# Two layer norms moved behind their products, linear attention's squares on ScalarE, the first two routings merged, and all five orders rewritten

## The chip, the cores and the metric

One core of a Trainium2 chip runs the whole program. The metric is device microseconds of one launch, as the median of several runs; smaller is better. The program issues its instructions to five engines that run in parallel: TensorE (matmuls and transposes, PE in the profile; its weight loads are PEld), VectorE (DVE), ScalarE (ACT), GpSimd (POOL) and SyncE (SP), which here only starts transfers. Every dependence between engines, and nearly every one within an engine, is a semaphore wait written in the kernel.

## What is computed

The input x is (4, 256, 128), a batch of 4 sequences with 256 tokens of 128 features, in fp32, and ctx is a context of the same shape. Four residual blocks follow one another:

```python
x = x + tanh(g_xattn[0]) * attention(layernorm(x), ctx, ctx, adj, mask)   # 16 heads of 8, bias adj, mask, softmax
x = x + tanh(g_ffn[0])   * moe(layernorm(x))         # 16 experts of 32 in 4 groups, 4 chosen, and a shared one of 256
x = x + tanh(g_xattn[1]) * linear_attention(layernorm(x), ctx)            # 8 heads of 64
x = x + tanh(g_ffn[1])   * tanh(layernorm(x) @ W1 @ W2 @ W3 + bias)
```

with, for the two blocks that the change touches most,

```python
# linear_attention: q = LN(x @ Wq) * g + b;  q = softmax over each head's 64 features * 8
#                   k = softmax over the tokens;  ctx = k^T v  per head
#                   out = LN(q @ ctx) * g' + b';  return out @ Wout
# moe routing: scores = sigmoid(x @ R);  2 best of 4 groups (by their two best scores);  4 best experts in these
#              w = scores of the chosen / their sum
def layernorm(x): return (x - mean(x)) / sqrt(var(x) + 1e-5)
```

## The kernel before

Tokens lie on the 128 partitions in 8 tiles, two per batch (C = 2), and everything stays in SBUF. The work is cut into small named steps with their batch number: `x2.1` is step x2 of batch 1. Each engine's steps stand in a string written out by hand (`PE_ORDER`, `DVE_ORDER`, `ACT_ORDER`, `POOL_ORDER`, `SP_ORDER`, lines 58 to 122), and each engine runs its string strictly from left to right. A number behind `@` in `PE_ORDER` is the PSUM bank that the step fills; a step that takes a bank waits until the step before it in that bank is drained. A wait for another step is worked out from that step's place in its own string (`done_at`, `filled_at`, `drained_at`), so a string can be rearranged without touching the functions.

The stages, and the names that are used further on:

- **Start.** `ldctx`, `ldwkq`, `ldwvo`, `ldx` and others load from HBM. `kproj`, `qproj`, `vproj` project for the first attention; `kh`/`ks` and `qh`/`qs` split keys and queries into three bf16 parts, which SP and ACT copy by DMA into `kst` and `qst` (`kst.n.p`, `qst.n.p`; n is a chunk: batch 0, batch 1, batches 2 and 3). `k1`, `kmax`, `kexp`, `ktp`, `kEn`, `kctx`, `ctx`, `ctxt`, `cbd` prepare the keys of linear attention, which depend on ctx alone. `msr` clears most of `qst` on ScalarE. `adjm.b` (POOL, L556) or `adjmv.b` (DVE, L914) makes the additive mask of batch b after `maskld.b`; `adjT`, `addld`, `mneg.b`, `maskTld.b` and `maskrow.b` make and move the transposed one.
- **Attention.** For each of 64 heads of batches, `S.i` (L1328, two heads at a time) makes the scores, `mx.i` (DVE, L1000) takes the row maxima with two instructions of 128x256, `mtp.g`, `mrow.g` and `mdma.g` bring eight heads' maxima into `qst`, `T.j` (L1342) makes the transposed scores with mask and maximum in them, `exp.j` exponentiates on ScalarE and `V.n` multiplies by the values; `ev`, `otp`, `norm`, `atp`, `attnT`, `aproj` and `x1.b` (DVE, L1029) end the block.
- **Experts.** `x1.b` ends with bn_stats and bn_aggr (`ln_stats`, L903). `pw.1.b` (POOL, L516) makes the reciprocal deviation and the shift, `apa.1.b` (ACT, L754) applies them, `tp.1.b` transposes and `xT.1.b` copies out. `logit.b`, `elog.b`, `rg.n` and `re.n` (DVE, L1039 and L1071) route, `ws.n` (POOL) splits the weights in three bf16 parts, `wtp.b`, `combT.b`, `comb.b.r`, `cm.b.r` spread them over the experts; `gu.b.n`, `th.b.n`, `hid.b.n` are gate and up of six chunks, `down.b` the way back, and `x2.b` (DVE, L1119) adds to x and takes the statistics of the next norm. n of `rg`, `re` and `ws` numbers `ROUTES` (L33), four routings of one batch each.
- **Linear attention.** The same chain with n = 2: `pw.2.b`, `apa.2.b`, `tp.2.b`, `xT.2.b`, then `q.b.r` and `gram.b`, `qvar.b` and `qr.b` for the variance of the projected row without reading the whole of it, `z.b.r`, `zs.b.r`, `qe.b.r`, `etp.b.r`, `qET.b.r`, the products `oa.b.r` and `ob.b.r`, `on.b.r` (DVE, L1163), which divides by the softmax sums and takes the mean and variance of 512 features, `or.b` (POOL), `ntp.b.r`, `onT.b.r`, `proj.b`, `x3.b` (DVE, L1183).
- **Last block.** `pw.3.b`, `apa.3.b`, `tp.3.b`, `xT.3.b`, `ffn.b` (L1499) with the three matrices multiplied together beforehand (`fa12`, `w3`) and the bias added by a matmul of its own (`fbp`, L605, prepares its operand), `fh.b` (tanh), `x4.b`, `store.b`.

The string of VectorE runs in batch order with the steps of several batches mixed; the end of it is `... z.3.1 on.2.0 on.2.1 on.3.0 on.3.1 x4.0 x3.1 x3.2 x3.3 x4.1 x4.2 x4.3`. SP's string begins `ldctx.0 ldidb.0 ldwkq.0 ldctx.1 ldw1.0 ldctx.2 ones.0 ldadj.0 maskTld.0 ldadjT.0 kst.0.0 maskTld.1 kst.0.2 kst.0.1 kst.1.0 qst.0.0 kst.1.2 ldct.0 kst.2.1 addld.0 maskrow.1 ldwvo.0 maskld.0 ...`.

## Time and profile before

| | us |
|---|---|
| median of 3 runs | 199.26 (198.62 to 200.23) |
| the profiled execution | 197.83 |
| its span, from the first to the last instruction | 196.0 |
| TensorE busy in the span | 171.7 |
| VectorE busy | 157.9 |
| ScalarE busy | 107.4 |
| GpSimd busy | 87.8 |

The profiled execution's own time is 1.8 us more than its span. The mean clock granted to TensorE over the span is 0.98 of the full one. The 16 DMA engines are busy mostly in the first 60 us and hardly afterwards. Engines' names in the rows are PE, PEld, DVE, ACT, POOL and SPq (SP's queue of DMA issues). L12 is line 12 of the kernel; a helper's line such as L1214 (all transposes) or L710 (all plain copies out of PSUM by ScalarE) stands for several steps.

### The profile page before, as it was taken

The page shows a single profiled execution, that of the slowest core. Times are in us where ns is not written, and L with a number is a line of the kernel's source. Part 1 is how long each engine was busy: PE and PEld are TensorE (multiplying, and loading weights), DVE is VectorE, ACT ScalarE, POOL GpSimd, SP SyncE. Part 2 cuts the span into 40 slices and gives each one's busy share as a digit, 9 for nine tenths or more (in the row PEclk, how much of TensorE's full clock was granted, in tenths as well). Part 3 has the DMA queues.
Part 4 walks back from the last instruction along what each step waited for, and adds up shares of the span by engine and source line. Part 5 has one row for each costly group of instructions (what it writes and reads, how often), then busy time and mean ns, then how long its engine had stood idle before and what let it go on. Part 6 is the DMA issues. An engine that isn't in the chain of part 4 may idle for free.

```text
span 196.0 us, 5043 instructions
## 1 busy us (share of the span) xinstructions
PE 171.7 (88%) x1528; PEld 114.4 (58%) x1528; DVE 157.9 (81%) x650; ACT 107.4 (55%) x263; POOL 87.8 (45%) x159
## 2 busy tenths in 40 slices
PE   0996358999999989999999999999999899999842
PEld 0443157434444344365486578887885696889731
DVE  3397955999996998489879258999989999999931
ACT  3346947912749628866936955325334457157272
POOL 8869950076976870200111204017134666372460
PEclk9999958999999999999999999999999999999998
DMA  5893998746781000000000000000000000000002
GB/s 144 257 269 91 228 205 231 223 129 201 231 263 53 6 1 3 27 8 1 3 1 0 3 5 0 0 3 2 2 0 3 0 0 0 3 3 0 30 0 80
DMA packets 13182, 13.28 MB, mean 68 GB/s; under 512 B 1988, under 2 KB 10596, under 8 KB 13156
## 3 DMA queue, kind: packets, MB, share of 16 engines
q1 hardware_dynamic: 11860, 12.00, 22.3%
q10 hardware_dynamic: 1296, 0.96, 1.6%
q8 instruction: 13, 0.21, 0.4%
q14 instruction: 13, 0.11, 0.2%
HBM read 7.94 MB, written 0.52 MB: 43 GB/s over the span
## 4 chain that ended last, share of the span: by engine, by line
PE 36%; DVE 23%; issue 12%; POOL 11%; DMA 9%; SPq 5%; ACT 3%; POOLq 0%; DVEq 0%; ACTq 0%
PE bank L1324 5%; PE bank L1418 4%; PE bank L1383 4%; PE bank L1214 4%; PE bank L1419 4%; DMA rows_in<-in_rows 3%; DVE on L1175 3%; SPq L443 3%; DVE ostat L1180 3%; PE bank L1445 3%; PE bank L1319 3%; DVE v L1157 3%; DMA wvo<-in_wvo 2%; POOL mask L562 2%; DVE unread L1012 2%
## 5 line engine op out<-in xcount | busy, mean ns | idle before, releaser
L1012 DVE CUSTOM_DVE_ANT_0 unread<-bank,adjm 128x256 bf16<-128x256 f32 x128 | 45.2, 420 | 4.7 <-PE bank L1314 4.5
L811 ACT ACTIVATE et<-bank 128x512 f32<-128x512 f32 x64 | 33.6, 618 | 4.3 <-PE bank L1319 2.5
L851 ACT ACTIVATE kEn<-bank 128x256 f32<-128x256 f32 x24 | 9.2, 383 | 20.3 <-PE bank L1419 19.3
L1324 PE MATMUL bank<-adds,identb 128*32 128x512 bf16 x256 | 19.1, 383 | 0.1
L1383 PE MATMUL bank<-et,vaug 128*32 128x256 f32 x256 | 16.4, 383 | 0.2
L1418 PE MATMUL bank<-xnT,w_gate 128*128 128x256 f32 x48 | 14.7, 387 | 0.2 <-DVE kEn L1111 0.2
L664 POOL CAST wparts<-wts 128x32 bf16<-128x32 f32 x4 | 0.8, 211 | 30.8 <-DVE wts L1088 30.8
L582 POOL TENSOR_SCALAR maskneg<-maskT 128x512 bf16<-128x512 int32 x4 | 7.8, 1944 | 15.2 <-DMA adds<-maskneg 13.4
L1419 PE MATMUL bank<-xnT,w_up 128*128 128x256 f32 x48 | 14.3, 379 | 0.0
L757 ACT ACTIVATE xn<-x,shift,rstd 128x128 f32<-128x128 f32 x24 | 10.6, 496 | 5.7 <-POOL shift L528 5.7
L1314 PE MATMUL bank<-kst,qst 64*128 64x256 bf16 x128 | 11.3, 272 | 1.2 <-DVE mxw L1012 1.0
L710 ACT COPY outT<-bank 128x256 f32<-128x256 f32 x16 | 6.3, 395 | 10.1 <-PE bank L1383 9.9
L520 POOL TENSOR_SCALAR negm<-mv 128x2 f32<-128x2 f32 (+1 forms) x15 | 3.6, 239 | 18.2 <-DVE mv L908 17.7
L526 POOL TENSOR_TENSOR rstd<-vare,half_neg 128x2 f32<-128x2 f32 (+1 forms) x15 | 11.1, 743 | 1.2
L1319 PE MATMUL bank<-qst,kst 64*128 64x256 bf16 x128 | 11.0, 272 | 0.8 <-DVE mxw L1012 0.3
L710 ACT COPY v<-bank 128x512 f32<-128x512 f32 x12 | 6.9, 578 | 8.6 <-PE bank L1308 5.4
L1445 PE MATMUL bank<-w_down,kEn 128*128 128x128 f32 x96 | 11.5, 277 | 0.0
L1445 PEld LDWEIGHTS bank<-w_down,kEn 128*128 128x128 f32 x96 | 11.0, 192 | 0.6 <-issue 0.5
L1383 PEld LDWEIGHTS bank<-et,vaug 128*32 128x32 f32 x256 | 7.4, 109 | 6.2 <-issue 2.0
L1111 DVE TENSOR_TENSOR kEn<-kEn,bank 128x256 f32<-128x256 f32 x24 | 10.1, 421 | 0.8
L1012 DVE DVE_READ_ACCUMULATOR2_ANT mxw<- 128x1 f32 x128 | 10.7, 83 | 0.0
L679 POOL TENSOR_TENSOR v<-v,zmx 128x512 f32<-128x512 f32 x8 | 8.4, 1045 | 4.9 <-DVE zmx L1161 4.9
(197 smaller groups left out, 423.2 us busy)
## 6 DMA issues: line engine op xcount, KB each, us to landing
maskT<-in_maskT SPq DMA_DIRECT2D x4, 256.0 KB, 5.3
mask<-in_mask SPq DMA_DIRECT2D x4, 256.0 KB, 4.8
l_in<-in_l SPq DMA_DIRECT2D x4, 256.0 KB, 4.8
kst<-kparts SPq DMA_DIRECT2D x12, 64.0 KB, 4.1
kst<-kparts SPq DMA_DIRECT2D x6, 128.0 KB, 3.3
adds<-adjparts SPq DMA_DIRECT2D x6, 128.0 KB, 4.0
qst<-qparts SPq DMA_DIRECT2D x6, 128.0 KB, 2.3
qst<-qparts SPq DMA_DIRECT2D x9, 64.0 KB, 2.4
```

The source lines that it names most:

```text
L526: ins = nc.gpsimd.tensor_tensor(rstd[:, ts], vare[:, ts], half_neg[:, 0:ts.stop - ts.start], ALU.pow)
L710: drain(nc.scalar.copy(dst, src), name, *at)
L757: last = nc.scalar.activation(xn[:, t, :], x[:, t, :], ACT.Identity, bias=shift[:, t:t + 1], scale=rstd[:, t:t + 1])
L811: drain(nc.scalar.activation(et[:, j % (2 * SH), :, :].rearrange("p c s -> p (c s)"), bank_of("T", j)[:, :], ACT.Exp), "T", j)
L1012: last = nc.vector.tensor_tensor_reduce(out=unread[:, i % 2, qc, :], in0=bank[:, qc * S:(qc + 1) * S], in1=adjm[:, b % 2, qc, :], scale=1. ...
L1314: return mm(bank_of("S", i)[:, qc * S:(qc + 1) * S], qst[p0:p0 + ROWS, s, b * S + qc * P:b * S + (qc + 1) * P], kst[p0:p0 + ROWS, s, toks( ...
L1319: return mm(bank_of("T", j)[:, kc * S:(kc + 1) * S], kst[p0:p0 + ROWS, s, b * S + kc * P:b * S + (kc + 1) * P], qst[p0:p0 + ROWS, s, toks( ...
L1324: last = mm(bank_of("T", j)[32 * r:32 * r + 32, :], identb[:, P:P + 32], adds[:, b % 2, r, :], start=first, stop=not first)
L1383: last = mm(bank[32 * k:32 * k + 32, 0:S], vaug[:, b * C + kc, h * AW:h * AW + 32], et[:, (n * SH + k) % (2 * SH), kc, :], start=(kc == 0) ...
L1418: mm(bank[:, 0:S], w_gate[:, c, :], xnT[:, toks(b)], start=True, stop=True)
L1419: fill(mm(bank[:, S:2 * S], w_up[:, c, :], xnT[:, toks(b)], start=True, stop=True), "gu", b, n)
L1445: last = mm(bank[:, r * E:(r + 1) * E], hid[:, c, r * P:(r + 1) * P], w_down[:, c, :], start=(n == 0), stop=(n == HC - 1))
```

## The change

- **Norms behind products.** `tp` of n = 2 and 3 transposes x itself, as soon as `down` or `proj` has been added to it; `apa.2`, `apa.3` and the shift of those norms are gone. The mean is taken out of the weights: the columns of W1 of the last block are centred (`fwc`, DVE), and the query weights are centred over the input features too (`wcm` on TensorE, `wcs` on VectorE, between `wqc` and `wqg`). The query's row scale comes back through `qr`, where the variance of the row enters a new term `qvx`; the last block's comes back in `fs`, a new VectorE step of two instructions per batch on the `ffn` bank that multiplies by the reciprocal deviation and adds the bias. So the bias matmul and `fbp` are gone. `x2` and `x3` no longer take statistics; `x2s` and `x3s` do that and stand behind them in the string. `pw.2.b` is gone, `pw.3.b` keeps two of its four instructions and sets the end of its step at the power.
- **Squares.** `on` no longer runs bn_stats and bn_aggr. Its two products also accumulate their sums, one small instruction makes minus the mean (`onm`), and a new ScalarE step `osq` squares the 512 features with that bias and accumulates; `or` works on the sum of squares.
- **Routing.** `ROUTES` has three entries: batches 0 and 1 together, 2, 3.
- **Orders.** All five strings and the banks are different throughout. In SP's, `ldwkq` is first, `ldadjT` and `ldadj` are 6th and 7th, `ldwvo` 8th, `ldw1.1` 9th; `adjm.0` is on POOL in place of `adjmv.0` on DVE; `wmean`, `bw`, `wcm`, `wcs` and `fwc` are among the heads of the attention.

```diff
-ROUTES = [(0, 1), (1, 2), (2, 3), (3, 4)]
+ROUTES = [(0, 2), (2, 3), (3, 4)]
 PE_ORDER = """
+kproj.0@0 kproj.1@1 k1.0@2 tp.0.0@3 qproj.0@4 vproj.0@5 k1.2@6 k1.3@7 vproj.1@0 tp.0.1@3 ktp.0@1 k1.1@2 kproj.2@4
+k1.5@0 k1.4@5 k1.6@2 ktp.1@6 ktp.2@3 qproj.1@6 k1.7@7 ktp.3@4 S.0@3 S.1@5 ktp.4@6 ktp.5@0 S.2@3 S.3@4 S.4@5 S.5@2
+ktp.6@3 S.6@1 S.7@4 S.8@6 S.9@5 kctx.1@3 S.10@2 S.11@1 tp.0.2@4 mtp.0@6 S.12@5 S.13@0 S.14@2 S.15@3 kctx.0@1 qproj.2@4
+ctx.0@6 mtp.1@5 ktp.7@0 S.16@7 S.17@2 S.18@3 S.19@1 ctx.1@5 kctx.3@6 kctx.2@0 ctx.3@4 T.0@5 T.1@6 ctx.2@7 T.2@2 T.3@3
...
+T.61@7 T.62@2 T.63@5 V.13@0 V.14@6 wtp.1@1 wtp.0@0 aproj.2@4 wqt@6 comb.0.0@0 comb.0.1@7 gu.1.1@2 gu.1.2@5 down.0@4
...
+oa.3.1@6 ob.3.1@5 ntp.3.0@1 tp.3.1@2 proj.2@0 ffn.1@4 ntp.3.1@3 tp.3.2@2 proj.3@5 ffn.2@6 tp.3.3@1 ffn.3@7
 DVE_ORDER = """
+msq st.0 ks.0 ks.1 st.1 kmax.0 qs.0 st.2 kmax.2 vb.1 vb.0 kmax.1 kmax.3 kmax.5 kmax.4 kmax.6 ks.2 qs.1 kmax.7 mx.0
...
+norm.1 mx.50 mx.51 mx.52 mx.53 mx.54 mx.55 mx.56 mx.57 mx.58 mx.59 mx.60 mx.61 x1.1 norm.2 hid.0.0 mx.62 hid.0.1 mx.63
+hid.0.2 hid.0.3 hid.0.4 hid.0.5 rg.0 re.0 x1.2 cm.0.0 cm.0.1 x2.0 x2s.0 hid.1.0 hid.1.1 hid.1.2 hid.1.3 cm.1.0 norm.3
...
+z.1.1 x2.3 x2s.3 z.2.0 z.2.1 on.0.1 on.0.0 qvar.3 on.1.1 z.3.0 on.1.0 z.3.1 x3.0 on.2.0 on.2.1 x3s.0 on.3.0 x3.1
+on.3.1 fs.0 x3s.1 x3.2 x3s.2 x4.0 fs.1 x3.3 x3s.3 x4.1 fs.2 fs.3 x4.2 x4.3
 ACT_ORDER = """
+ldx.0 ldcols.0 ldid.0 warm ldx.1 kh.0 ldx.2 kh.1 ldrows.0 xn0.0 xT.0.0 qh.0 kexp.0 xn0.1 qst.0.2 qst.0.1 msr kexp.1
+kexp.2 kh.2 xT.0.1 kEn.1 kexp.3 qh.1 kEn.2 tg kexp.4 kexp.5 kEn.3 kexp.6 kEn.0 kEn.4 kEn.6 ek0 xn0.2 thalf kEn.5 kc.1
...
 POOL_ORDER = """
+msh ms0.0 ms0.1 ms1 lnb msz pw.0.0 wqs adjT.0 adjT.1 adjT.2 pw.0.1 ms2 pw.0.2 adjm.0 mneg.0 mneg.1 adjm.1 tgbo xb1.0
...
 SP_ORDER = """
+ldwkq.0 ldctx.0 ldctx.1 ldw1.0 ldctx.2 ldadjT.0 ldadj.0 ldwvo.0 ldw1.1 ldidb.0 kst.0.0 ldct.1 ldct.0 kst.1.1 qst.0.0
+kst.1.2 kst.0.2 maskld.1 kst.0.1 kst.1.0 maskTld.1 maskld.0 ones.1 ones.0 maskTld.0 addld.0 kst.2.0 qst.1.0 ldmoe.4
+ldmoe.5 ldl1.3 ldmoe.1 ldffn.1 qst.1.1 maskrow.1 kst.2.1 kst.2.2 maskld.2 qst.1.2 maskrow.0 ldmoe.7 ldmoe.2 mdma.0
...
             def pw(n, b):
                 ins = nc.gpsimd.tensor_tensor(rstd[:, ts], vare[:, ts], half_neg[:, 0:ts.stop - ts.start], ALU.pow)
+                if n == 3:
+                    end(ins, "pw")
...
             def xb2(b):
-                pool.wait_ge(*done_at("ap", 2, b))
+                pool.wait_ge(*filled_at("tp", 2, b))
+                pool.wait_ge(*drained_at("gram", b))
...
             def qr_(b):
+                pool.wait_ge(*done_at("x2", b))
+                link(nc.gpsimd.tensor_scalar(qvx[:, ts], mv[:, ts, 1], EPS, EPS, ALU.add, ALU.mult))
                 pool.wait_ge(*drained_at("gram", b))
-                end(nc.gpsimd.tensor_tensor(qrstd[:, ts], qvar[:, ts], half_neg[:, 0:C], ALU.pow), "qr")
+                link(nc.gpsimd.tensor_tensor(qvx[:, ts], qvx[:, ts], qvar[:, ts], ALU.add))
+                end(nc.gpsimd.tensor_tensor(qrstd[:, ts], qvx[:, ts], half_neg[:, 0:C], ALU.pow), "qr")
...
+            def osq_(b, r):
+                t = C * b + r
+                act.wait_ge(*done_at("on", b, r))
+                end(nc.scalar.activation(osq_out[:, r, :], on[:, r, :], ACT.Square, bias=onm[:, t:t + 1],
+                                         accum_out=osq[:, t:t + 1]), "osq")
...
             def fh_(b):
-                act.wait_ge(*filled_at("ffn", b))
+                act.wait_ge(*done_at("fs", b))
...
+            def wcs():
+                dve.wait_ge(*filled_at("wcm"))
+                drain(nc.vector.scalar_tensor_tensor(wq_c, bank_of("wcm")[:, :], -float(I1 // E), wq_c, ALU.mult, ALU.add), "wcm")
+            def fwc():
+                loaded(dve, "ffn")
+                link(nc.vector.reduce_sum(fw_mean[:, :], fw_T, AX.X))
+                link(nc.vector.tensor_scalar(fw_mean[:, :], fw_mean[:, :], 1.0 / E, None, ALU.mult))
+                end(nc.vector.tensor_scalar(fw_T, fw_T, fw_mean[:, :], None, ALU.subtract), "fwc")
+            def fs(b):
+                dve.wait_ge(*filled_at("ffn", b))
+                dve.wait_ge(*done_at("pw", 3, b))
+                for r in range(C):
+                    of_tile = bank_of("ffn", b)[:, r * E:(r + 1) * E]
+                    last = nc.vector.scalar_tensor_tensor(of_tile, of_tile, rstd[:, C * b + r:C * b + r + 1], fb_row,
+                                                          ALU.mult, ALU.add)
+                end(last, "fs")
...
             def on_(b, r):
+                if b:
+                    dve.wait_ge(*done_at("osq", b - 1, r))
...
-                    drain(nc.vector.tensor_tensor(
-                        on[:, r, q * 256:(q + 1) * 256].rearrange("p (h e) -> p h e", h=4), ob[:, :, 0:D1],
-                        osum[:, r, 4 * q:4 * q + 4].unsqueeze(2).to_broadcast([P, 4, D1]), ALU.mult), name, b, r)
+                    drain(nc.vector.tensor_tensor_reduce(
+                        out=on[:, r, q * 256:(q + 1) * 256].rearrange("p (h e) -> p h e", h=4), in0=ob[:, :, 0:D1],
+                        in1=osum[:, r, 4 * q:4 * q + 4].unsqueeze(2).to_broadcast([P, 4, D1]), scale=1.0, scalar=0.0,
+                        op0=ALU.mult, op1=ALU.add, accum_out=ohs[:, t, q:q + 1]), name, b, r)
...
-                link(nc.vector.bn_stats(ostat[:, t, :], on[:, r, :]))
-                end(nc.vector.bn_aggr(omv[:, t, :], ostat[:, t, :]), "on")
+                end(nc.vector.scalar_tensor_tensor(onm[:, t:t + 1], ohs[:, t, 0:1], ohs[:, t, 1:2], per_i1[:, :], ALU.add, ALU.mult),
+                    "on")
...
             def tp(n, b):
+                    pe.wait_ge(*drained_at("down" if n == 2 else "proj", b))
+                    transposes([x[:, C * b + r, :] for r in range(C)], "tp", n, b)
...
             def ffn(b):
-                mm(bank[:, 0:C * E], thirds[:, :], fbparts[:, :, :].rearrange("p r e -> p (r e)"), start=True, stop=False)
```

## Rows read from the trace of the kernel before

**Rows 1.** Stretches: us, busy PE, PEld, DVE, ACT, POOL, clock, DMA share
```profile
0.00:32.19 32.19, 19.81 (x67) 12.11 (x68) 20.20 (x52) 17.90 (x45) 23.23 (x43) 0.89 0.78 196
32.19:49.74 17.55, 16.52 (x130) 8.12 (x130) 17.32 (x89) 8.35 (x23) 7.39 (x6) 1.00 0.66 200
49.74:111.78 62.04, 60.18 (x795) 30.86 (x794) 50.79 (x259) 43.03 (x101) 24.03 (x39) 1.00 0.15 45
111.78:182.25 70.47, 68.42 (x497) 58.12 (x494) 63.15 (x229) 32.38 (x81) 27.77 (x58) 1.00 0.01 2
182.25:196.00 13.75, 6.81 (x50) 5.22 (x48) 6.41 (x24) 5.76 (x14) 5.40 (x14) 0.96 0.11 38
```

**Rows 2.** Order of time on TensorE: down.3, etp.1.0 (start us, us, what)
```profile
155.16 2.84 PE L1445 MATMUL bank<-w_down,kEn 128*128 128x128 f32 x24
157.83 0.60 PE L1214 MATMUL bank<-ident,v 128*128 128x128 f32 x4
```

**Rows 3.** Order of time on VectorE: rg.1's first instruction; x2.0, behind re.1
```profile
114.53 0.35 DVE L1049 RECIPROCAL score<-elog 128x32 f32<-128x32 f32 x1 [5.29 <-ACT elog L839]
...
118.81 0.48 DVE L1123 SCALAR_TENSOR_TENSOR x<-bank,tg_half,x 128x256 f32<-128x256 f32 x1
```

**Rows 4.** Stretch from wvo's arrival to S.0, TensorE: us, busy, clock
```profile
26.83:32.19 5.36, 5.36 (x29) 0.60 0.80 162
```

**Rows 5.** Order of time on TensorE at the start: vproj.1
```profile
26.83 2.08 PE L1254 MATMUL bank<-wvo,ctxT 128*128 128x128 f32 x8 [3.33 <-DMA wvo<-in_wvo]
```

**Rows 6.** Order of time on SP, DVE, POOL; DMA group: KB, us
```profile
23.27 0.45 SPq L465 DMA_DIRECT2D mask<-in_mask  x1
...
mask<-in_mask SPq DMA_DIRECT2D x4, 256.0 KB, 4.8
...
32.61 0.42 DVE L1012 CUSTOM_DVE_ANT_0 unread<-bank,adjm 128x256 bf16<-128x256 f32 x1
...
48.13 0.42 DVE L1012 CUSTOM_DVE_ANT_0 unread<-bank,adjm 128x256 bf16<-128x256 f32 x1
...
48.47 0.42 DVE L1012 CUSTOM_DVE_ANT_0 unread<-bank,adjm 128x256 bf16<-128x256 f32 x1
...
42.61 1.93 POOL L562 TENSOR_SCALAR mask<-mask 128x512 f32<-128x512 int32 x1
44.62 1.27 POOL L563 TENSOR_TENSOR adjm<-mask,adj 128x512 bf16<-128x512 f32 x1
```

**Rows 7.** Groups by line and shape: busy us, mean ns, idle before
```profile
L863 ACT ACTIVATE v<-v 128x512 f32<-128x512 f32 x8 | 5.1, 632 | 6.3 <-POOL v L679 6.3
...
L781 ACT ACTIVATION_READ_ACCUMULATOR kE<-bank,kmx 128x1 f32 x16 | 3.3, 205 | 0.0
...
L1504 PE MATMUL bank<-fbparts,thirds 96*128 96x256 bf16 x4 | 1.1, 270 | 1.5 <-issue 1.0 <-ACT xnT L710 0.5
...
L714 ACT ACT_TABLE_LOAD x1 | 1.3, 1283 | 2.1 <-issue 2.1
```

**Rows 8.** Order of time on VectorE: one on step, the next's start
```profile
177.31 0.23 DVE L1171 RECIPROCAL osum<-bank 128x4 f32<-128x4 f32 x2
...
178.44 0.69 DVE L1180 BATCH_NORM_STATS2 ostat<-on 128x6 f32<-128x512 f32 x1
...
179.16 0.18 DVE L1181 BATCH_NORM_AGGREGATE omv<-ostat 128x2 f32<-128x6 f32 x1
179.26 0.23 DVE L1171 RECIPROCAL osum<-bank 128x4 f32<-128x4 f32 x2
```

**Rows 9.** Order of time in the tail, all engines
```profile
184.86 0.58 DVE L1189 SCALAR_TENSOR_TENSOR x<-bank,orstd,x 128x128 f32<-128x128 f32 x2
...
186.16 0.58 DVE L1189 SCALAR_TENSOR_TENSOR x<-bank,orstd,x 128x128 f32<-128x128 f32 x2
...
190.36 0.88 ACT L757 ACTIVATE xn<-x,shift,rstd 128x128 f32<-128x128 f32 x2 [0.17 <-POOL shift L528]
...
193.41 0.48 DVE L1198 SCALAR_TENSOR_TENSOR x<-fh,tg,x 128x256 f32<-128x256 f32 x1 [1.39 <-ACT fh L880]
```

168 lines of the change are left out of this document (77 added, 91 removed).

## The prediction

> **What bounds the kernel now.** I read the busy time of each engine by stretch first. The cuts are the first score product S.0 (32.19), the first transposed score T.0 (49.74), the last T (111.78) and the end of the last `on` product (182.25) [rows 1]. TensorE is idle for 12.4 us before S.0, 1.0 us up to T.0, 1.9 us up to the last T, 2.1 us up to 182.25 and 6.9 us in the tail. That is 24.3 us, and 171.7 us of work. A busy TensorE could still be a stretched one, so I looked at the pace in its order of time: 24 matmuls of `down` start at 155.16 and the next group starts at 157.83, 111 ns each with no gap between groups [rows 2]. I therefore read TensorE as full from S.0 to 182. VectorE is nearly as full: 63.2 of 70.5 us in the fourth stretch [rows 1], and 5.3 of its idle there is one wait, at 114.53 [rows 3]; behind it, it runs almost without a break. So a saving on VectorE alone is worth only what TensorE waits for it, and a saving of latency counts where both drain: the start and the tail.
>
> **The start.** TensorE stands from about 23.5 to 26.83 for `wvo`, which SP issues late, and then works to 32.19 at a granted clock of 0.60 [rows 4, 5]. At the upper level (2.4 GHz) those 5.4 us would hold 0.60 x 5.4 = 3.2 us of work, so the lower level costs 2.1 us there. VectorE's first `mx` is at 32.61 [rows 6].
>
> **The change, part by part.**
>
> *Order of the start.* `ldwvo` moves from about the 31st DMA of SP to the 8th, so both `vproj` come before `ktp.0`, and I expect neither the 3.3 us wait nor the low clock behind it. The next gate is mx.0, and it needs three things. (i) VectorE has the same list before mx.0 as now, less `adjmv`: 20.2 us [rows 1] less 1.1, of which some 1.7 lie before the first key projection is there at about 6.8. That ends at 24.2 without waits; with the waits for `x2`, for `vproj` and for ScalarE, where the long `msr`, three `kexp` and `kh.2` stand ahead of `qh.1`, I put `qs.1` and `kmax.7` near 28 (they could end anywhere from 25 to 31). (ii) The mask: `maskld.0` has about 29 DMAs ahead of it on SP. Ten plain loads at 0.45 us (this one's own issue takes that) and 19 others at about 0.6 us, from 0.7, give 17, plus 2 of waits for `ks.1` and `qh.0` give 19, against 23.27 now; it lands in 4.8 us [rows 6]. (iii) `adjm.0` is now POOL's, at 1.93 + 1.27 us [rows 6], so it is ready at 19 + 4.8 + 3.3 = 27.1. So mx.0 is at about 28.2, 4.4 us earlier. Behind it the saving shrinks, because VectorE takes 0.70 us for each `mx` and TensorE has only 8.4 us of work up to S.15 against 16 x 0.70 = 11.2 us: 2.7 us idle where now it is 1.0. T.0 comes at 27.7 + 16.5 + 2.7 = 46.9 against 49.74, less 0.5 us for the two S it no longer has ahead. **Start: -2.3 us**, nearly all of it the clock (2.1).
>
> What queues behind new waits there: SP now stands at `maskrow.1` for POOL's `mneg.1`, fourth behind `adjm.0` (27.1 + 2 x 1.93 = 31.0, the same operation and shape as adjm's first), and behind it wait `qst.1.2`, which S.16 needs at 39, and `mdma.0`, which T.0 needs at 47. Ten issues at 0.6 end at 37. It is covered by 2 us for S.16.
>
> *TensorE's work.* The bias product of `ffn` goes: 4 x 0.27 us [rows 7]. The new `wcm` (128x512 fp32) is eight times 128 columns, 0.9 us by the pace of `down` [rows 2]. `fbp` leaves POOL, where it lay beside other work. Sum: **0**.
>
> *Routing of batches 0 and 1 together.* One pass of `rg` and `re` takes from 114.53 to 118.81, 4.3 us, on 128x32 tiles where most of each 0.2 us is fixed [rows 3]. Four passes become three. The merged one does twice the elements and four `max`/`match_replace` pairs where there were two; I add 1.1 us. VectorE saves 3.2 us, POOL's `ws` one pass of 1.1. What it delays: comb.0 needs `ws.0`, which needs logit.1. From S.63 TensorE has about 20 us up to wtp.0 (five `gu`, 16 T, three V); VectorE and POOL need 14.5 + 1.5 us for `x1.1` to `ws.0`. It is hidden by 4 us; with that cover gone each us late is a us of TensorE.
>
> *Squares on ScalarE.* An `on` step of now takes 1.95 us, from 177.31 to 179.26, of which bn_stats and bn_aggr are 0.82 [rows 8]. The accumulating products have no row for this shape; by `mx`, the same operation at 128x256, the pair costs 0.70 us [rows 6] against the 0.8 to 0.9 that two products with their wait take now; if the broadcast operand is dearer, the pair costs at most 0.2 more. The mean costs one small instruction, 0.18 by bn_aggr [rows 8]. I take 1.25 us: -0.7 x 8 = -5.6 us of VectorE, from -4 to -5.6. ScalarE gets 8 x (0.63 + 0.21) us of squares [rows 7] and loses eight `apa` of 0.88 [rows 9]; it is busy 32.4 of 70.5 us in that stretch [rows 1].
>
> *Norms behind products.* x2 and x3 go straight to `tp`. Now stands between: statistics, four POOL instructions, two on ScalarE. The variance comes back in `qvx` (POOL, +0.45 us per batch, beside work) and in `fs`: two 128x128 instructions from PSUM, priced by x3's pair at 0.6 us per batch [rows 9], **+2.4 us of VectorE**, all in the tail. `fwc` (0.6) and `wcs` (0.75) go among the `mx`, where VectorE has 11.2 us idle in the third stretch [rows 1].
>
> *Middle.* Counted from x1.2 on by start-to-start times, VectorE now has 68.7 us (18 `hid` 14.2, 8 `z` 11.1, 8 `on` 10.0, two routing passes 8.6, the rest x, cm, fs and small steps) and TensorE 67.2 us (17 `gu` 14.7, `down` 10.7, `proj` 7.2, `oa` and `ob` 7.1, `q` 6.9, the rest transposes and small products), both estimates: they stay equal within 2 us, so what VectorE saves turns into little. **0**, from -2 (all waits of the fourth stretch gone) to +2.
>
> *Tail.* Now x3.3 ends at 186.8 and x4.3 at 193.9: 7.1 us, paced by POOL's three `pw` in a row and then ScalarE [rows 9]. New, tp, xT and ffn follow x3.3 at once, and x3s.3 and pw.3.3 lie beside them, so VectorE's own list is the longest. From on.3.1's end VectorE has thirteen steps (fs.0 to x4.3): four fs at 0.65, three x3s at 0.7 and two x3 at 0.6 (an x3 with its statistics is 1.30, from 184.86 to 186.16 [rows 9]), four x4 at 0.48, in all 7.8 us, and 2.1 us for the store: 9.9 instead of 13.75 us [rows 1]. Only 3.8 instead of 6.8 us of TensorE's work is left there, however; it has to be done before. **Tail: -3.85 + 3.0 = -0.85 us.** With the slack that this leaves in stages three and four I count another -0.3.
>
> Sum: -2.3 - 0.85 - 0.3 = **-3.4 us**: span 192.6. The profiled execution took 197.83 us with a span of 196.0; the median of the runs is 199.26, so I predict 199.3 - 3.4 = **195.9 us**.
>
> **Rivals.**
>
> A, *TensorE is not the bound*. For it: VectorE is unbroken behind 114.53. Against it: 111 ns a matmul without gaps [rows 2]. Then VectorE's 5.6 + 3.2 us come in full, less 2.4 of `fs`: 6.4 + 2.3 = 8.7, hence 190.6 us. The Trainium skill (Perfetto Trace Analysis, section Identifying the Most-Contended Engine) calls matmul busy time a bad measure of how near TensorE is to its limit and takes the share of weight loads instead. By it, the third stretch has room (PEld 30.9 of 62.0 us [rows 1]) and the fourth little (58.1 of 70.5).
>
> B, *the start gives nothing*: another transfer takes the place of `wvo`, or the clock falls anyway in the waits between 19 and 27. T.0 is then at 49.2 to 50 and 198.2 us remain, or 199.3 if the tail's gain goes too.
>
> C, *slower: the mask is late*. Place: mx.0 behind POOL's adjm.0 behind `maskld.0`. Every us of mx.0 past 28.2 costs one. SP's issues waited for their producers in the kernel before, where the mask was issued at 23.27; if so again, mx.0 is at 31.5 and the time is 199.2. Slower by over 1% needs mx.0 past 33.5, the mask issued past 25.4.
>
> D, *slower: the square needs another table*. A table load takes 1.28 us [rows 7], there is one in the whole kernel, and squares stand between exponentials and tanh some eight times: 16 loads, 20 us on ScalarE, perhaps 10 on the path: 206 us. For it: no square in this trace. Against it: Exp, Tanh, Identity and Copy share one load here. The Trainium skill (ScalarE: Activation LUTs, section Table sets) says cheap functions are in every set, though it does not list the square; by it this falls away.
>
> E, *the change does not do what it says*: the new order, made by hand or planner for other durations, leaves waits of 2 to 8 us in stages three and four: 198 to 204 us.
>
> **How the numbers follow.** Forecast 0.43, A 0.12, B 0.20, C 0.10, D 0.03, E 0.12. The forecast's own range is 193.5 to 197.5 (start +-1.5, middle +-2). The whole: A reaches below 192, C, D and E above 200; with 192.0 to 199.8 about 2 in 10 stay out. One per cent is about what a measurement here can tell from no change, so faster is below 197.3: the forecast nearly whole (0.40), A, a little of B and E: 0.58. Slower, above 201.3: D, 0.04 of C and 0.07 of E: 0.14. Within: 0.28.
>
> **What would show it.** Start: no wait for `wvo`, clock near 1.0 from 10 to 35, mx.0 at 28, T.0 at 47; a first `mx` past 31 proves C or B. Squares: `on` start to start 1.25 us and one table load. Routing: one pass on 128x64 at about 5.4 us, no TensorE wait at wtp. Middle: TensorE idle 4 us or less from T.0 to on.3.1; far less than 67 us of TensorE's work done back to back would prove A. Tail: on.3.1 to the end 10 us. The prediction falls if the middle idles by over 6 us, or if the head of the kernel is not 2 us shorter.

## The result and the profile after

The changed kernel takes **192.81 us** (median of 4 runs, 191.85 to 193.20), the kernel before 199.22 us in the same series; ratio 0.967, 95% interval 0.961 to 0.972. I forecast 195.9 us (192.0 to 199.8). The direction was right, but the gain is 6.4 us where I wrote 3.4. The profiled execution of after took 191.85 us with a span of 189.9, against 197.83 and 196.0 of before: 6.1 us between the spans. Both profiled executions were faster than the median of their kernel, by 1.0 and 1.4 us.

Stretches of after, cut as [rows 1] cuts before, at S.0, T.0, the end of the last T and the end of the last `on` product (us of the stretch, then busy us of PE, PEld, DVE, ACT and POOL, granted clock, DMA share):

```profile
0.00:25.82 25.82, 19.68 (x63) 10.73 (x64) 17.77 (x48) 15.02 (x38) 18.10 (x39) 1.00 0.78 222
25.82:45.62 19.80, 16.91 (x128) 8.40 (x128) 19.20 (x94) 11.57 (x32) 17.37 (x16) 1.00 0.76 203
45.62:109.47 63.85, 61.95 (x806) 33.13 (x806) 50.49 (x260) 42.05 (x100) 18.03 (x22) 1.00 0.17 45
109.47:179.00 69.53, 66.34 (x497) 56.32 (x488) 58.55 (x223) 34.88 (x85) 24.22 (x51) 1.00 0.01 1
179.00:189.90 10.90, 5.54 (x46) 4.90 (x44) 7.11 (x28) 4.07 (x10) 3.71 (x8) 0.96 0.15 50
```

Against [rows 1] the stretches changed by -6.4, +2.3, +1.8, -0.9 and -2.9 us. TensorE is idle 6.1 us before S.0 (12.4 before), then 2.9, 1.9, 3.2 and 5.4. The granted clock before S.0 is 1.00, not 0.89. That column doesn't tell all of the first 14 us: two `vproj` products of after, the same eight matmuls each, took 1.92 and 1.05 us.

```profile
11.32 1.92 PE L1292 MATMUL bank<-wvo,ctxT 128*128 128x128 f32 x8
...
15.73 1.05 PE L1292 MATMUL bank<-wvo,ctxT 128*128 128x128 f32 x8
```

The start of after in order of time: S.0 on TensorE, the issue of mask 0 on SP, then VectorE's `kmax.7`, first `mx` and the wait of TensorE for it (start us, us, what, idle before):

```profile
19.80 0.43 SPq L469 DMA_DIRECT2D mask<-in_mask  x1
...
25.82 0.40 PE L1359 MATMUL bank<-kst,qst 64*128 64x256 bf16 x4
...
26.86 0.69 DVE L939 TENSOR_SCALAR kmx<-kmx,cols_in 128x2 f32<-128x2 f32 x1
27.66 0.42 DVE L1036 CUSTOM_DVE_ANT_0 unread<-bank,adjm 128x256 bf16<-128x256 f32 x1
...
28.50 0.39 PE L1359 MATMUL bank<-kst,qst 64*128 64x256 bf16 x4 [0.99 <-DVE mxw L1036]
```

The mask was issued at 19.8 (forecast 19), mx.0 started at 27.66 (28.2), S.0 at 25.82 (27.7) and T.0 at 45.62 (46.9; [rows 6] and [rows 4] are the same places before).

One `on` step of after on VectorE, and the next one's start, against [rows 8]:

```profile
171.41 0.24 DVE L1200 RECIPROCAL osum<-bank 128x4 f32<-128x4 f32 x2
171.69 0.42 DVE L1204 CUSTOM_DVE_ANT_1 on<-bank,osum 128x256 f32<-128x256 f32 x1
172.04 0.08 DVE L1204 DVE_READ_ACCUMULATOR2_ANT ohs<- 128x1 f32 x1
172.04 0.42 DVE L1204 CUSTOM_DVE_ANT_1 on<-bank,osum 128x256 f32<-128x256 f32 x1
172.38 0.08 DVE L1204 DVE_READ_ACCUMULATOR2_ANT ohs<- 128x1 f32 x1
172.57 0.22 DVE L1210 SCALAR_TENSOR_TENSOR onm<-ohs,per_i 128x1 f32<-128x1 f32 x1
172.77 0.25 DVE L1200 RECIPROCAL osum<-bank 128x4 f32<-128x4 f32 x2
```

1.36 us from start to start (1.30 at 161.8, forecast 1.25) for 1.95 before. There is one table load in the whole of after, so rival D is out.

The tail of after, behind x3.3 (for [rows 9]):

```profile
183.02 0.61 DVE L1219 SCALAR_TENSOR_TENSOR x<-bank,orstd,x 128x128 f32<-128x128 f32 x2 [0.23 <-PE bank L1541]
183.68 0.44 PE L1247 MATMUL bank<-ident,x 128*128 128x128 f32 x2 [0.26 <-DVE x L1219]
184.15 0.37 ACT L707 COPY xnT<-bank 128x256 f32<-128x256 f32 x1 [0.95 <-PE bank L1247]
184.62 0.68 PE L1550 MATMUL bank<-w,xnT 128*128 128x128 f32 x4 [0.51 <-issue]
185.80 0.62 DVE L994 SCALAR_TENSOR_TENSOR bank<-bank,rstd,ffn_in 128x128 f32<-128x128 f32 x2 [0.47 <-POOL rstd L531]
186.33 0.47 DVE L1230 SCALAR_TENSOR_TENSOR x<-fh,tg,x 128x256 f32<-128x256 f32 x1
186.89 0.38 ACT L883 ACTIVATE fh<-bank 128x256 f32<-128x256 f32 x1 [1.15 <-DVE x L1230]
187.31 0.48 DVE L1230 SCALAR_TENSOR_TENSOR x<-fh,tg,x 128x256 f32<-128x256 f32 x1 [0.51 <-ACT fh L883]
```

From the start of x3.3 to the start of x4.3 it is 4.3 us; before it was 7.3. Transpose, copy and product follow x3.3 at once; the chain is then held by GpSimd's `pw.3.3` (fs.3) and by x4.2, for which fh.3 waits.

### The profile page after: what moved, and what is told of

Read it like the earlier page. It is cut to its first block, busy times and chain, and to the rows that moved or that the text cites. A ratio compares the mean times of both kernels' runs of the same rounds, so it can differ in the third digit from the quotient of the medians.

```text
span 189.9 us, 5014 instructions
## 1 busy us (share of the span) xinstructions
PE 170.4 (90%) x1526; PEld 113.5 (60%) x1526; DVE 153.1 (81%) x650; ACT 107.6 (57%) x263; POOL 81.4 (43%) x134
## 4 chain that ended last, share of the span: by engine, by line
PE 43%; DVE 20%; issue 12%; DMA 8%; SPq 7%; POOL 5%; ACT 2%; POOLq 0%; DVEq 0%; ACTq 0%
PE bank L1247 7%; PE bank L1369 5%; PE bank L1428 5%; SPq L447 5%; PE bank L1520 4%; PE bank L1541 4%; DVE kEn L1134 4%; PE bank L1364 3%; DMA l_in<-in_l 3%; DMA w1kv<-in_w1kv 3%; DMA mask<-in_mask 2%; PE bank L1463 2%; PE bank L1464 2%; POOL mask L571 2%; POOL maskneg L591 2%
## 5 line engine op out<-in xcount | busy, mean ns | idle before, releaser
L1369 PE MATMUL bank<-adds,identb 128*32 128x512 bf16 x256 | 18.6, 383 | 0.3 <-DVE mxw L1036 0.3
L658 POOL CAST wparts<-wts 128x32 bf16<-128x32 f32 (+1 forms) x3 | 0.7, 220 | 36.3 <-DVE wts L1112 36.3
L525 POOL TENSOR_SCALAR negm<-mv 128x2 f32<-128x2 f32 (+1 forms) x7 | 1.7, 236 | 31.7 <-DVE mv L912 31.5
L1364 PE MATMUL bank<-qst,kst 64*128 64x256 bf16 x128 | 10.3, 272 | 0.4 <-DVE mxw L1036 0.4
L571 POOL TENSOR_SCALAR mask<-mask 128x512 f32<-128x512 int32 x4 | 7.7, 1934 | 6.8 <-DMA mask<-in_mask 6.2
L1359 PEld LDWEIGHTS bank<-kst,qst 64*128 64x128 bf16 x128 | 4.5, 94 | 10.0 <-issue 5.8
L1280 PE MATMUL bank<-ctxT,w1kv 128*128 128x512 f32 x16 | 9.8, 732 | 0.8 <-DMA w1kv<-in_w1kv 0.5
L1464 PEld LDWEIGHTS bank<-xnT,w_up 128*128 128x128 f32 x48 | 9.1, 190 | 1.2
```

What stands on the lines that cost most here:

```text
L571: link(nc.gpsimd.tensor_scalar(mask[:, b % 2].bitcast(F32), mask[:, b % 2], 0.0, NEG, ALU.is_equal, ALU.mult))
L1359: return mm(bank_of("S", i)[:, qc * S:(qc + 1) * S], qst[p0:p0 + ROWS, s, b * S + qc * P:b * S + (qc + 1) * P], kst[p0:p0 + ROWS, s, toks( ...
L1364: return mm(bank_of("T", j)[:, kc * S:(kc + 1) * S], kst[p0:p0 + ROWS, s, b * S + kc * P:b * S + (kc + 1) * P], qst[p0:p0 + ROWS, s, toks( ...
L1369: last = mm(bank_of("T", j)[32 * r:32 * r + 32, :], identb[:, P:P + 32], adds[:, b % 2, r, :], start=first, stop=not first)
L1464: fill(mm(bank[:, S:2 * S], w_up[:, c, :], xnT[:, toks(b)], start=True, stop=True), "gu", b, n)
```

## The experiments

A run is compared below at five places of its profile, which are cut once more so that all kernels can be cut alike: S.0, the first score product inside T.0, the end of the last one, the start of the last `on` step and the end of the span. "Ratio" is to the kernel before of the same series, with its interval; after itself was run in one series only, at 0.967 (0.961 to 0.972). The places are those of one profiled execution of each kernel; those of a_r4 and b_osq took 1.8 and 1.3 us more than the median of their kernel, that of b_norm 1.7 us less. In the last `on` step of after, of every a_ kernel but a_bn and of b_nobn, b_norm and b_osq2, TensorE's products come so late that its two reciprocals stand apart; the column has the second, up to 0.38 us behind the step's own start.

| kernel | S.0 | T.0 | last T | last on | end | last T to end | ratio |
|---|---|---|---|---|---|---|---|
| before | 32.2 | 50.3 | 111.3 | 181.2 | 196.0 | 84.7 | |
| after | 25.8 | 46.2 | 108.9 | 177.7 | 189.9 | 81.0 | 0.967 (0.961 to 0.972) |
| b_wkq | 31.7 | 49.8 | 110.9 | 180.8 | 196.1 | 85.3 | 1.000 (0.996 to 1.003) |
| b_wvo | 31.8 | 50.1 | 111.1 | 181.0 | 196.6 | 85.5 | 1.000 (0.996 to 1.004) |
| b_start | 27.1 | 47.1 | 111.7 | 181.6 | 197.2 | 85.5 | 1.001 (0.998 to 1.005) |
| b_start2 | 25.6 | 47.4 | 110.9 | 180.8 | 196.2 | 85.3 | 0.996 (0.992 to 1.000) |
| b_start3 | 26.6 | 46.6 | 109.8 | 179.6 | 195.0 | 85.2 | 0.994 (0.990 to 0.999) |
| b_norm | 30.8 | 49.1 | 115.3 | 190.3 | 203.8 | 88.6 | 1.046 (1.039 to 1.053) |
| b_norm2 | 31.2 | 49.3 | 113.0 | 183.6 | 197.0 | 84.0 | 1.006 (1.003 to 1.009) |
| b_osq | 32.7 | 50.9 | 111.9 | 182.3 | 199.4 | 87.5 | 1.009 (1.005 to 1.013) |
| b_osq2 | 31.2 | 49.3 | 110.4 | 181.0 | 197.4 | 87.0 | 1.012 (1.008 to 1.017) |
| b_nobn | 32.3 | 50.4 | 111.4 | 180.6 | 195.3 | 83.9 | 0.992 (0.989 to 0.995) |
| b_nope | 30.8 | 50.5 | 111.5 | 181.4 | 197.0 | 85.5 | 1.002 (0.998 to 1.007) |
| a_bn | 26.3 | 46.6 | 109.8 | 181.4 | 194.4 | 84.6 | 0.992 (0.989 to 0.995) |
| a_pe | 26.0 | 47.3 | 110.0 | 181.8 | 194.0 | 84.0 | 0.984 (0.979 to 0.989) |
| a_dve | 25.2 | 45.9 | 109.9 | 183.9 | 196.1 | 86.2 | 1.000 (0.997 to 1.003) |
| a_r4 | 26.7 | 48.3 | 117.3 | 187.0 | 199.2 | 81.9 | 1.006 (1.001 to 1.010) |
| a_wqm | 26.9 | 46.9 | 112.3 | 180.9 | 193.2 | 80.9 | 0.982 (0.976 to 0.988) |
| a_early | 26.4 | 48.0 | 111.2 | 179.9 | 192.2 | 81.0 | 0.975 (0.969 to 0.981) |
| a_oldstart | 30.5 | 52.1 | 118.1 | 186.8 | 199.1 | 81.0 | 1.015 (1.010 to 1.021) |

The table reads best by its columns. Kernels with the same order up to T.0 differ there by up to 2.4 us from one execution to the next (a_dve 45.9, after 46.2, a_bn 46.6, a_pe 47.3, a_r4 48.3). A good part of this is TensorE's clock. From S.0 to T.0 it was granted at 1.00 in after, a_bn, a_dve, a_wqm, b_start and b_start3, and the stretch is 20.0 to 20.7 us; in a_pe, a_r4, a_early and b_start2 the mean is 0.92, and it is 21.4 to 21.8 us (a_early and b_start2 have an order of their own in part of it). The same four matmuls in after and in a_early, where TensorE had waited 1.35 us just before:

```profile
31.68 1.97 PE L1343 MATMUL bank<-kEn,v 128*128 128x512 f32 x4
...
32.36 3.67 PE L1343 MATMUL bank<-kEn,v 128*128 128x512 f32 x4
```

Why S.0 itself moves (25.2 to 26.9 in the a_ kernels with the new head) was not looked into.

Behind the last T the DMA share is 0.01, and equal orders repeat: 80.9 to 81.0 us in four kernels with the new order, 84.7 to 85.5 in six with the old. **So behind the last T the changed kernel is 3.7 us or more shorter whatever the start did.** Not all of this is gain. TensorE's work there went from 75.7 to 72.4 us, with 1.1 us of bias products left out, and VectorE's from 69.6 to 65.7; ahead of it, between T.0 and the last T, TensorE's grew from 59.2 to 60.9 us and the stretch from 61.0 to 62.8. From T.0 to the end after is 2.0 us shorter, where my forecast had about 1.2.

### The start

b_wkq and b_wvo change one word of SP's order each:

```
- ldctx.0 ldidb.0 ldwkq.0 ...            (b_wkq)
+ ldwkq.0 ldctx.0 ldidb.0 ...
- ldadj.0 maskTld.0 ... maskrow.1 ldwvo.0   (b_wvo)
+ ldadj.0 ldwvo.0 maskTld.0 ... maskrow.1
```

> The kernel before, with one edit: the load of wkq is the first on SP instead of the third. In the kernel before, kproj.0 starts at 5.26, when wkq has landed; in the changed kernel at 4.05, and wkq is first there too. Theory 1 (the head is a chain, every microsecond counts): kproj.0 at 4.0 to 4.3 and the end 1.2 us earlier, about 198.0. Theory 2 (TensorE's wait for wvo at about 23.5 to 26.8 swallows it, since wvo's place on SP is unchanged behind issues that wait for other producers): kproj.0 as early, the wait for wvo longer by 0.5 to 1.2 us, S.0 still at 31.5 to 32.2 and the time 199.0 to 199.4.

kproj.0 started at 4.11 and S.0 only 0.5 us earlier; no gain: theory 2.

> The kernel before, with one edit: the load of wvo is the eighth on SP instead of the 22nd word of its order; TensorE's order is unchanged. My prediction's step: the wait of 3.3 us for wvo goes, and with it the granted clock of 0.60 behind it, worth 2.1 us. Then S.0 starts near 26.8, and mx.0 is next held by the mask (issued at 23.3 plus 0.45, landed at about 28.5) and adjmv.0 on VectorE with vb.1 and vb.0 behind it, so near 31.0 instead of 32.6. T.0 1.6 to 2 us earlier and the time 197.3 to 197.9. Rival: the clock falls anyway, because TensorE then waits longer for mx: S.0 at 27 to 29 but T.0 at 49 or later and the time 199. Second rival: VectorE's list is the gate of T.0 and nothing comes of it.

The wait for `wvo` is gone and nothing comes of it: the time is that of the rivals. TensorE and ScalarE of b_wvo in order of time:

```profile
24.45 0.67 PE L1237 MATMUL bank<-xnT,wkq 128*128 128x256 f32 x2 [3.04 <-issue]
...
21.33 2.75 ACT L724 COPY qst<-zero_col 128x3072 f32<-128x3072 f32 x1 [1.28 <-issue]
23.99 0.37 ACT L710 COPY xnT<-bank 128x256 f32<-128x256 f32 x1
```

A wait of 3.04 us stands at nearly the same place: qproj.1 needs xT.0.1, which is queued on ScalarE behind `msr` (2.75 us). From 24.45 to S.0 the granted clock was 0.60, as in [rows 4]. So the wait that I priced had a second one right under it; the new order removes that too (`msr` runs at 16.3 there). Moving `ldwvo` alone is not enough.

b_start, b_start2 and b_start3 put the changed kernel's head before the old rest, each with the seam mended:

```
 PE_ORDER   = changed up to S.33 (b_start: V.1), then as before
 DVE_ORDER  = changed up to mx.25 (b_start: ctxt.2), then as before
-ctxt.3 ctxt.2 wqm mx.20 ...             (b_start3 only)
+ctxt.3 ctxt.2 mx.20 ... mx.27 wqm mx.28
```

> The kernel before with the changed kernel's order of all five engines up to V.1 (on TensorE), ctxt.2 (VectorE), ev.1 (ScalarE), cbd.2 (GpSimd) and all of SP's; everything behind it in the order before, four routing passes, bn_stats in on, norms ahead of the products. By my prediction's start term the time is 199.3 - 2.3 = 197.0 with T.0 at 46.9. By the trace of the changed kernel the start is worth what T.0 shows there, 45.6 against 49.7: 4.1 us, so 195.2. Rival: the start's gain is given back in the third and fourth stretch, where VectorE is nearly full; then T.0 is near 45.6 and the time is still 197 or more.

> As b_start, but the changed kernel's order is kept further: TensorE up to S.33, VectorE up to mx.25, ScalarE up to ev.3. In b_start T.0 came 3.2 us earlier and the last T 0.4 us later, with a hole of TensorE at 54 to 61, where T.12 stood in a bank whose S was not reduced yet; a seam of mine and not the change. Theory 1: the hole was all that took the gain, so with it gone the last T ends 3 us earlier than in the kernel before (108.3) and the time is 195.0 to 195.6. Theory 2: the third stretch gives the gain back wherever the seam lies, since from S.0 on its pace is set by VectorE's mx and by masks and transfers that come when they came before: last T at 110.5 or later and 197.5 or more.

> As b_start2, with VectorE's wqm at the place it has in the kernel before (behind mx.27) instead of behind ctxt.2. In b_start2 VectorE stood 3.3 us at wqm for the load of w1q, which landed at 52.7, and TensorE then waited about 4 us for mx between 53 and 74; T.0 was 2.9 us earlier than in the kernel before and the last T only 0.4. Theory 1: that wait takes the start's gain; with it gone the last T ends 2 to 3 us earlier than before (108.3 to 109.3) and the time is 195.5 to 196.5. Theory 2: the pace of VectorE's mx list to x1.0 (VectorE was busy 8.0 of 8.0 us at 64 to 72 in both) takes it anyway: last T at 110.5 or later and 197.5 or more.

In all three T.0 comes 2.9 to 3.7 us earlier, and the last T 0.4 us later, 0.4 earlier and 1.5 earlier: b_start went as its rival said, b_start2 as theory 2. b_start3 between T.0 and the last T:

```profile
46.55:109.77 63.22, 59.25 (x790) 30.96 (x790) 49.55 (x253) 41.91 (x99) 22.67 (x36) 1.00 0.17 45
```

and TensorE's two longest waits in it:

```profile
60.45 0.62 PE L1324 MATMUL bank<-adds,identb 128*32 128x512 bf16 x8 [1.51 <-DMA qst<-mrow]
62.15 0.30 PE L1214 MATMUL bank<-ident,mxw 128*128 128x128 f32 x1 [0.55 <-DVE mxw L1012]
```

TensorE is idle 4.0 us in this stretch, 1.9 in the kernel before: it now waits for maxima and the transfer behind them. The measured time falls by 0.6% (1.2 us). So in the old order the head alone is worth about a third of the 3.7 us that it shows at T.0. Both of that run's theories hold in part.

a_oldstart is the other half: old head (up to S.33 and mx.25), new rest.

> The changed kernel with the start of the kernel before: all five engines' orders as in the kernel before up to S.33 (TensorE), mx.25 (VectorE), ev.2 (ScalarE), cbd.1 (GpSimd), and all of SP's; behind that everything as changed. b_start3 was the other half (new start, old rest) and gained 1.0 us at the end of 3.7 us at T.0. Theory 1 (the new rest lets the start's gain through, because its TensorE always has other work while it waits for mx): the old start costs here what it costs at T.0, 3.5 to 4 us: 196.3 to 196.8. Theory 2 (the third stretch swallows any start): 1 to 1.5 us, 193.8 to 194.3, and most of the whole gain is then the new rest.

It is slower than both kernels: 5.9 us later than after at T.0 and 9.2 at the last T. But 2.5 and 2.2 us of that are new waits for maxima at 49 and 63, at my seam, and the granted clock was 0.94 and 0.97 in these two stretches. Neither theory's time came, and it doesn't tell theory 1 from 2; it shows only that the rest behind the last T (81.0 us) is untouched by the head.

a_early and a_wqm try the waits that after's own head shows:

```
- ... kst.0.2 maskld.1 kst.0.1 kst.1.0 maskTld.1 maskld.0   (a_early, SP)
+ ... kst.0.2 maskld.0 kst.0.1 kst.1.0 maskTld.1 maskld.1
- kmax.6 ks.2 qs.1 kmax.7 mx.0 mx.1 mx.2 mx.3               (a_early, DVE)
+ kmax.6 ks.2 qs.1 mx.0 mx.1 mx.2 mx.3 kmax.7
- ctxt.3 ctxt.2 wqm mx.20 ... mx.25 fwc                     (a_wqm, DVE)
+ ctxt.3 ctxt.2 mx.20 ... mx.25 wqm fwc
- cbd.2 wqc mneg.2                                          (a_wqm, GpSimd)
+ cbd.2 mneg.2 wqc
```

> The changed kernel with the loads of mask 0 and mask 1 changed round on SP (issued at 15.3 instead of 19.8) and kmax.7 moved behind mx.3 on VectorE. There mx.0 started at 27.66, held by adjm.0 (27.53) and by VectorE's own kmax.7 (27.55) at once, 1.8 us after S.0. Theory 1: mx.0 starts 1.2 us earlier, at 26.3 to 26.6, TensorE's 2.5 us of waits for mx up to T.0 shrink, and the end comes 0.8 to 1.2 us earlier: 191.6 to 192. Theory 2: the third stretch swallows it, or mask 1's later load takes its place: 192.6 to 193.

mx.0 came at 26.94, 0.53 us after S.0 instead of 1.84, but TensorE's idle time between S.0 and T.0 stayed at 2.7 us (2.9 in after), and the ratio 0.975 doesn't beat 0.967: theory 2 by the measured time. Its profile can't say more, for it is one of those with a clock of 0.92 there, and T.0 came 1.8 us later than in after (48.0).

> The changed kernel with wqm moved on VectorE from behind ctxt.2 to behind mx.25, and on GpSimd mneg.2 ahead of wqc; all else as changed. There VectorE stood 3.3 us for w1q's load at 48 to 51.5, and TensorE waited 1.0 us for mx at 53 to 54.4. Theory 1 (TensorE is full from there to the tail): the end comes 0.5 to 1 us earlier, 191.8 to 192.3. Theory 2 (a wait of VectorE in the third stretch is covered): no change, 192.5 to 193.

Worse than either theory said. `wcm` doesn't wait, but `wmean` behind it does, 2.1 us at 63.3, for GpSimd's `wog`, which stands behind `wqc` and so behind the late `wqm`. After the wait the granted clock was 0.73 and 0.78 (63 to 66, 66 to 70). VectorE's 3.3 us for the load were covered, while a late `wqm` isn't.

### Which engine bounds the fourth stretch

This is the step on which the forecast stood or fell. b_nope and b_nobn take work from one engine of the kernel before, a_pe and a_dve add some to one engine of after. b_nope leaves out three of six chunks of every `down` product, b_nobn the variance in the last norm of linear attention, so their times are those of a kernel with less to do.

```
 for n, c in enumerate(GU):                              (b_nope, in down)
+    if n in (1, 3, 4): continue
-link(nc.vector.bn_stats(ostat[:, t, :], on[:, r, :]))   (b_nobn, in on_)
-end(nc.vector.bn_aggr(omv[:, t, :], ostat[:, t, :]), "on")
+end(nc.vector.memset(omv[:, t, :], 1.0), "on")
-for n, c in enumerate(GU):                              (a_pe, in down)
+for n, c in [*enumerate(GU)] * (2 - r):
+for _ in range(2 if n < 3 else 1):                      (a_dve, in hid_)
     link(nc.vector.scalar_tensor_tensor(sil[:, r, :], ...))
```

> The kernel before without three of the six chunks in every down product (half the experts' share of the output is left out): 48 of 96 matmuls less, 48 x 0.111 = 5.3 us less work for TensorE in the fourth stretch, none less for VectorE. If TensorE is the bound: 4 us or more earlier, 193.5 to 195. If VectorE is: 0 to 1.5 us, 197 to 198.5.

> The kernel before without bn_stats and bn_aggr in the eight on steps: a constant stands for the variance, so the last norm of linear attention's output is left out and VectorE has 8 x 0.72 = 5.8 us less in the last quarter; nothing is given to another engine and no order changes. My forecast's step (TensorE is full there, so the middle gains 0): 197.5 to 199. If VectorE is the bound from x1.1 on (it has no wait at all between 118 and 184 in the kernel before): from the last T to the end 80 to 81.5 us instead of 84.7 to 85.5, and 193.5 to 195.

> The changed kernel with the first half of each down product made twice (12 more matmuls of 128 columns in each of four batches, whose sums are thrown away by the second start): 48 x 0.111 = 5.3 us more work for TensorE, none for anyone else. If TensorE is the bound of the fourth stretch, where it is idle 3.2 of 69.5 us, the time grows by 4.5 to 5.3 us: 197.3 to 198.1. If VectorE is the bound there, part of it hides: 193 to 196.

> The changed kernel with the first of VectorE's two hid instructions made twice for three of the six hid of each batch (12 x about 0.44 = 5.2 us more work for VectorE between 100 and 155, the same values written again), none for anyone else. a_pe, 5.3 us more for TensorE in that stretch, cost 3.0 us behind the last T. If TensorE is the bound and VectorE only follows: 0 to 1.5 us, 192.8 to 194.3. If both are bounds by turns, about as much as a_pe: 195 to 196.5. If VectorE is the bound: 4.5 us or more, 197.3 or later.

The stretch from the last T to the last `on` (columns as above) in the kernel before:

```profile
111.31:181.22 69.91, 67.86 (x492) 57.13 (x493) 62.17 (x226) 32.85 (x83) 27.77 (x58) 1.00 0.01 2
```

in b_nope:

```profile
111.51:181.41 69.90, 64.19 (x444) 51.78 (x444) 62.15 (x225) 32.83 (x83) 27.77 (x58) 1.00 0.01 2
```

in b_nobn:

```profile
111.43:180.59 69.16, 67.61 (x491) 56.94 (x490) 57.31 (x220) 32.87 (x83) 27.73 (x58) 1.00 0.01 2
```

in after:

```profile
108.93:177.65 68.72, 65.53 (x491) 55.26 (x491) 57.34 (x218) 34.54 (x84) 24.61 (x52) 1.00 0.01 1
```

in a_pe:

```profile
109.99:181.75 71.76, 70.23 (x538) 60.78 (x539) 57.76 (x217) 34.14 (x84) 24.52 (x52) 1.00 0.01 2
```

and in a_dve:

```profile
109.91:183.86 73.95, 67.44 (x490) 56.24 (x491) 61.67 (x228) 34.48 (x84) 24.61 (x52) 0.98 0.01 1
```

Forty-eight matmuls less, 3.7 us of TensorE's busy time (67.86 to 64.19), leave the length at 69.90, to 0.01 us: **TensorE does not bound this stretch of the kernel before.** VectorE does, but TensorE stands right under it: without 4.9 us of VectorE's work it is 0.75 us shorter (1.1 by the last step's own start), for VectorE then waits 4.0 us for products. The waits of before between 112 and 182 (engine, line, for whom: us, times, longest):

```profile
DVE score L1049 <- ACT elog L839: 5.3, 1, 5.3
PE bank L1214 <- ACT xn L757: 0.6, 1, 0.6
PE bank L1463 <- DVE kEn L1117: 0.6, 1, 0.6
PE bank L1463 <- ACT onT L710: 0.4, 1, 0.4
PE bank L1418 <- DVE kEn L1111: 0.2, 1, 0.2
```

and the new ones of VectorE in b_nobn:

```profile
DVE osum L1171 <- PE bank L1474: 2.6, 6, 0.8
DVE v L1157 <- PE bank L1462: 0.8, 1, 0.8
DVE w1kv L1142 <- PE bank L1454: 0.6, 1, 0.6
```

VectorE has a single wait there in the kernel before, at the head of the stretch; TensorE has four small ones. In after, 48 matmuls more (4.7 us of TensorE's busy time in this row) cost 3.0 us behind the last T. Twelve instructions more for VectorE (4.3 us of busy time here) cost 5.2: all of it. a_pe came in at 195.4 us and a_dve at 198.1, both where VectorE was to be the bound. b_nope took 198.7 us, no less than the kernel before, as it should if VectorE is the bound; b_nobn took 196.6, between its two theories.

After has this bound only from about 118 on. At the head of the stretch it is VectorE that waits for TensorE, for x1.2 at 112.2 and for x2.0 at 117.9:

```profile
DVE x L1057 <- PE bank L1446: 3.3, 1, 3.3
DVE x L1147 <- PE bank L1490: 3.2, 1, 3.2
```

a_pe lengthens the second of these waits to 4.6 us, which is 1.4 of its 3.0.

### The parts alone and undone

b_osq and b_osq2 put the squares alone into the kernel before, a_bn takes them alone out of after.

```
+osq.0.0 onT.0.0 ... osq.1.1 onT.1.1 qET.2.1 qe.3.0 apa.3.0 ... xT.3.0 osq.2.0 onT.2.0   (b_osq, ACT)
+osq.0.0 onT.0.0 ... osq.1.1 onT.1.1 qET.2.1 qe.3.0 osq.2.0 apa.3.0 qET.3.0 osq.2.1 ...  (b_osq2, ACT)
```

> The kernel before with only the squares moved: on makes its sums in the products and one small instruction for the mean, ScalarE squares, each osq put ahead of its onT in ScalarE's order; nothing else moves. By my prediction: VectorE saves 0.7 us a step, 5.6 us in all, TensorE is the bound, so the middle gains 0 and the time stays at 198 to 199.3. My rival A (TensorE is not the bound): VectorE's saving comes in full, 5.6 us less the drain: 193.0 to 194. In between, if VectorE is the bound only from x2.3 (160) to on.3.1, where the eight on steps stand: 2 to 4 us, 195 to 197.

> As b_osq (the squares alone in the kernel before), with ScalarE's order mended: osq.2.0 ahead of apa.3.0, osq.2.1 behind qET.3.0, osq.3.0 ahead of fh.0. In b_osq on.3.0 had waited 2.1 us and on.3.1 0.6 us for squares queued behind those, and the gain was lost. If VectorE bounds the last quarter, 2.5 to 3.5 us come back against b_osq: 195.5 to 197 here. If not: 198 or more, as in b_osq.

> The changed kernel with only the squares undone: bn_stats and bn_aggr on VectorE in every on step, no osq on ScalarE; all orders as changed. By my prediction the middle doesn't feel it (TensorE is the bound) and only the tail's slack pays: 192.8 to 193.5. If VectorE bounds the stretch of the eight on steps, it costs up to 8 x 0.65 = 5.2 us: 195 to 198.

Alone the squares cost 0.9 and 1.2%; the mended order left one wait for squares of 0.9 us where there had been 2.1 and 0.6, but from the last T to the last `on` it stayed at 70.65 us, with as much work for TensorE as before (67.7 us), a new wait of it for ScalarE's `apa` (1.15 us at 176.7) and 1.7 us of VectorE's for products; and the tail is longer (16.4 us, in part by its clock of 0.78, see below). Both runs are above the time that my forecast gave for the squares alone, and far from rival A's. Undone in after, they cost 2.9 us up to the last `on` and 0.7 us in the tail, 3.6 in all (3.3 and 0.4 by that step's own start):

```profile
109.80:181.44 71.64, 66.68 (x494) 55.50 (x492) 60.73 (x208) 30.09 (x72) 24.59 (x52) 1.00 0.01 1
```

The ratio goes from 0.967 to 0.992. Behind the last T a_bn has as much work for VectorE as the kernel before (69.6 us in both) and 2.1 us less for TensorE, and is as long: 84.6 us for 84.7. The same edit is a loss in one order and 3.6 us in the other.

b_norm and b_norm2 are the norms alone. The diff is that of the change without routing, squares and start; b_norm2 mends two places of mine, `wcm` later and `zs.3.1` ahead of `pw.3.0`.

> The kernel before with only the norms behind the products: x2 and x3 go straight to their transposes, the reciprocal deviations are multiplied in at qvx and fs, fwc, wcm and wcs take the means out of the weights, the bias product goes. Four routing passes, bn_stats in on, the start as before; the last steps (from on.3.0 on) in the changed kernel's order. By my prediction: -0.85 us in the tail and 0 in the middle, 198.1 to 198.6 us, with 10 us from the end of on.3.1 to the end. By the trace of the changed kernel the tail is worth 2.4 to 2.9 us: 196.4 to 196.9. Rival: extra waits in the fourth stretch, since the order there was laid out for apa between x2 and tp.2: 199 or more.

> As b_norm, with two of my orders mended that made TensorE wait there: wcm stands later (it had waited 2.6 us for w1q's chain at 73), and zs.3.1 stands ahead of pw.3.0 on GpSimd (etp.3.1 had waited 4.3 us). By my prediction the norms alone are worth -0.85 to -1.2 us: about 197.5. By the changed kernel's trace the tail gives 2.4 to 2.9 us: 195.5 to 196. Rival: VectorE's 2.4 us of fs and the later qr lengthen the last 25 us before the tail, and it is 199 or more.

Both runs were slower than the kernel before, as the rivals said. The seams cost 7 us in b_norm. In b_norm2 the tail from the last `on` is 13.4 us (14.8 before, 12.25 after), so 1.4 of its 2.5 us come with the norms and the last steps' order. The two other stretches grew by 2.7 us (63.74 for 61.02 from T.0 to the last T, 1.4 of it idle TensorE) and 0.7 us. VectorE has 2.0 us more to do behind the last T than in the kernel before (71.6 for 69.6), which fits a bound on VectorE.

a_r4 splits the merged routing pass in after:

```
-ROUTES = [(0, 2), (2, 3), (3, 4)]
+ROUTES = [(0, 1), (1, 2), (2, 3), (3, 4)]
-... mx.57 mx.58 ...                  -wtp.1@1 wtp.0@0 ... down.0@4 tp.1.2@1
+... mx.57 rg.0 re.0 mx.58 ...        +wtp.0@1 ... down.0@4 wtp.1@1 tp.1.2@1
```

`combT.1` on ScalarE and `ws.0`, `ws.1` on GpSimd are moved to match.

> The changed kernel with four routing passes instead of three: batch 0's own pass stands behind mx.57, batch 1's where the merged one stood; wtp.1 and combT.1 stand behind down.0. By my prediction the merge saves VectorE about one pass of 4.3 us and the time 0, since TensorE is the bound: 192.5 to 193.5 here. Rival: from logit on VectorE is the bound too, then up to 3 to 4 us come back: 195 to 197.

At 199.3 us it is slower than even the rival's range. The extra pass costs more than its 4.3 us: the stretch from T.0 to the last T is 69.0 us for 62.8. TensorE stood 3.7 us at aproj.1, which the profile puts down to maxima queued behind the pass, and then worked at a granted clock of 0.66 from 100 to 105:

```profile
100.77 1.20 PE L1446 MATMUL bank<-wvo,attnT 128*128 128x128 f32 x4 [3.69 <-DVE mxw L1036]
```

VectorE is idle 12.8 us in that stretch of after, yet a pass in the middle of it isn't hidden. Another place could be cheaper; I did not try one.

## Why the prediction was right and wrong

By the cuts of [rows 1], forecast and measured, in us:

| term | forecast | measured |
|---|---|---|
| T.0 (two S fewer ahead of it: 0.5 of it) | -2.8 | -4.1 |
| T.0 to the last `on` product's end | +3.0 moved work, -0.3 slack, +0.5 the two S | +0.9 |
| tail | -3.85 | -2.85 |
| sum | -3.4 | -6.1 |

**Start, mis-sized.** The mask's issue, adjm.0 and mx.0 came within 0.8 us of my list, and the clock stayed up between 15 us and T.0, so rivals B and C are out; E too, with 5.1 us of TensorE's idle time from T.0 to 179 for 3.9. S.0 came at 25.8 and not at 27.7. TensorE was idle 6.1 us ahead of it, where my list left 10.0 (12.4 less 2.4), and was busy for 2 us more there than I assumed (19.7 for 17.7), in part because its groups ran at about half pace up to 14 us, as the two `vproj` above; in the kernel before they did so up to 10.6. 1.2 us of the idle time is kproj.0, which I never priced: `wkq` is first on SP now. I had also given the whole gain of the clock to one wait; b_wvo shows that the wait under it would have brought the clock down again. And it is at T.0 that 4.1 us show: b_start3 carries 1.5 of its 3.7 us to the last T.

**The step that failed: "I therefore read TensorE as full from S.0 to 182".** From it I took both a 0 for what VectorE saves in the middle and a full price of +3.0 us for the work that leaves the tail. The middle came 2.3 us better than that. The 0 is wrong because TensorE was not the bound: b_nope takes 3.7 us of TensorE's work away without any effect on the stretch, and giving the squares back to VectorE (a_bn) lengthens after's by 2.9 us. The +3.0 is wrong in size. The sum of TensorE's work between T.0 and 182 did not grow at all: 60.18 + 68.42 = 128.6 us [rows 1] became 61.95 + 66.34 = 128.3, since the bias products left and only 1.3 us (6.81 to 5.54) left the tail, not 3.0. Counted on TensorE alone, this term is the whole miss of the middle: 3.8 us less work than I had in it, 1.5 us more idle time. What 3.0 us more of TensorE's work would have cost there, no run shows; in after 4.7 us more cost 3.0. Of the two engines that [rows 1] shows nearly full, I took the one whose matmuls stand without gaps [rows 2] although my own count had VectorE's list longer (68.7 for 67.2 us), and passed over the row that points the other way: VectorE has one wait in the fourth stretch [rows 3] and none behind it, while TensorE has four small ones. The 111 ns pace is real; it only says that TensorE works while it works.

Rival A in its strong form (all of VectorE's 5.6 + 3.2 us come in) is wrong as well. b_nobn gives 0.75 (1.1) of 4.9 us up to the last `on`, and 0.8% in all. Two engines bound this stretch within about a microsecond of each other. Taking from either alone, in the old order, gives 0 to 1.1 us (b_nope, b_nobn); adding to either, in the new one, costs 3.0 to 5.2 (a_pe, a_dve). The change takes 4.8 us from VectorE (62.17 to 57.34) and 2.3 from TensorE (67.86 to 65.53) there, and its order fits both. The Trainium skill (Perfetto Trace Analysis, section Identifying the Most-Contended Engine) compares VectorE by its occupancy and TensorE by the share of its weight loads and of its peak arithmetic, and takes the highest. By occupancy and weight loads VectorE comes first in that stretch, 62.2 of 69.9 us against 57.1, and b_nope agrees; I had quoted the rule for TensorE's share alone and given it 0.12.

**Squares.** The step is 1.30 to 1.36 us (1.25), which makes 4.7 to 5.2 us for eight steps where I wrote 5.6, and the table load stayed one. Its worth was read as 0 and is 3.6 us in after's order.

**Routing.** One pass fewer, no wait at `wtp` to speak of; "0" was wrong for the place where a_r4 puts the pass.

**Tail.** 10.9 us instead of the 9.9 that I counted. I added up VectorE's own list (7.8 us); it has four waits in it, one for TensorE (0.23 us), two for GpSimd (0.29, 0.47) and one for ScalarE (0.51). That both the norms and the squares shorten it, b_norm2 (-1.4) and a_bn (+0.7 without them) show.

**Open.** How much of the 3.7 us behind the last T belongs to the edits and how much to the new order can't be told apart: the norms and the squares alone, in the old order, give a loss, and the new order without the squares (a_bn) is no shorter there than the old. What comes of the norms undone in the new order was not tried. The routing pass in the old order, and the new order without any of the edits, weren't tried either. Of the 4.1 us at T.0 the old rest kept 1.5 up to its last T; what the new rest keeps, a_oldstart doesn't tell.

## What to carry to other kernels

Where two engines are both nearly full, look at who waits for whom before choosing the bound: the engine without waits is the first to suspect, and the test is to take work from each alone. Here, where they were within a microsecond, single edits measured as nothing or as a loss, while one of them undone in the full change cost 2.5%; so an edit that fails alone is not yet refuted. Behind a wait that you remove, read what else the waiting step needs and when that comes.

## What the runs showed of the hardware

The granted clock of TensorE fell in the tail too. Two groups of `ffn` matmuls in b_nope, the same instructions, 1.7 us apart:

```profile
187.86 0.44 PE L1214 MATMUL bank<-ident,xn 128*128 128x128 f32 x2 [1.66 <-ACT xn L757]
188.81 0.27 PE L1506 MATMUL bank<-fbparts,thirds 96*128 96x256 bf16 x1 [0.51 <-issue]
188.92 0.61 PE L1509 MATMUL bank<-w,xnT 128*128 128x128 f32 x4
...
190.66 1.06 PE L1509 MATMUL bank<-w,xnT 128*128 128x128 f32 x4
```

0.61 us, then 1.06, at a granted clock near 0.5 (1.2 GHz), after waits of 1.66 and 0.51 us. The profiled before has the same waits at 187.7 and kept 0.96 [rows 1]; so it comes in some executions and not in others. It is worth 0.8 us of the tail there (15.6 us from the last `on` for 14.8). The profiled before is the exception: five more kernels with its tail (b_wkq, b_wvo, b_start, b_start2, b_start3) had mean clocks from 0.78 to 0.86 there and took 15.3 to 15.6 us. The new tail kept its 12.2 to 12.3 us in seven kernels, at mean clocks from 0.84 to 0.97. So the two spans compared above may understate what the new tail is worth, by 0.5 to 0.8 us.

In the head it is the same: one order ran from S.0 to T.0 in 20.3 us (after, clock 1.00) and in 21.4 and 21.6 (a_pe and a_r4, clock 0.92). That is more than a_early's edit was meant to bring, so the clock of the stretch has to be read beside its length.
